# Three shared score banks and spread entry loads in an attention and mixture-of-experts layer

**Profiler page.** How to read it: one execution, slowest core, us unless ns; L and a number is a source line. 1 busy time by engine, 2 the same in 40 slices (tenths; PEclk the granted TensorE clock), 3 DMA queues, 4 the chain that set the end, 5 groups by cost and what they waited for, 6 DMA issues and landing times.

```text
span 2551.4 us, 37133 instructions; the slowest of 8 cores (2540.6 to 2551.4 us)
## 1 busy us (share of the span) xinstructions
PE 2419.3 (95%) x11860; PEld 1054.8 (41%) x11860; DVE 1445.5 (57%) x2411; ACT 1351.8 (53%) x1603; POOL 135.4 (5%) x142
## 2 busy tenths in 40 slices
PE   2999997899999999999999989999999999999999
PEld 0333442344444444444444434444444444444444
DVE  3555573555555555555555676666666555556656
ACT  2433432699999999999999972131311112111111
POOL 3000011000000000000000000000000000000000
PEclk8999998899999999999999999999999999999999
DMA  9332325524242424242323234445444466466454
GB/s 193 102 100 91 101 82 148 175 76 108 76 109 76 109 76 109 76 109 75 103 74 92 76 50 63 75 81 97 79 79 75 74 142 104 75 92 94 75 90 100
DMA packets 188349, 240.91 MB, mean 94 GB/s; under 512 B 9634, under 2 KB 142050, under 8 KB 186116
## 3 DMA queue, kind: packets, MB, share of 16 engines
q0 software_dynamic: 64784, 98.80, 23.8%
q1 hardware_dynamic: 123380, 139.74, 18.3%
HBM read 257.02 MB, written 63.50 MB: 126 GB/s over the span
## 4 chain that ended last, share of the span: by engine, by line
PE 87%; DVE 4%; DMA 3%; DVEq 3%; ACT 2%; issue 1%; SPq 0%; ACTq 0%
PE SP L421 52%; PE OB L421 14%; PE OA L421 13%; PE PP L421 8%; DMA big<-e_hbm 1%; DVE edgt L795 1%; DVEq L797 1%; DVE big L905 1%; DMA f32c<-brpad 0%; DMA k_hbm<-bfc 0%; ACT f32c L1095 0%; DMA e_hbm<-f32s 0%; DMA bfc<-gate_hbm 0%; DVEq L842 0%; SPq L276 0%
## 5 line engine op out<-in xcount | busy, mean ns | idle before, releaser
L1137 ACT ACTIVATE bfc<-SP 128x1024 bf16<-128x1024 f32 x1024 | 997.1, 1023 | 85.5 <-PE SP L421 73.1
L421 PE MATMUL SP<-big 66*128 66x512 bf16 (+4 forms) x3008 | 784.0, 353 | 9.0 <-ACT bfc L1137 5.5
L421 PE MATMUL SP<-big,f32s 128*128 128x512 bf16 x2880 | 639.6, 380 | 16.1 <-ACT f32c L1095 6.5
L1095 ACT ACTIVATE f32c<-SP 128x512 f32<-128x512 f32 x256 | 152.5, 597 | 666.7 <-PE SP L421 641.4
L421 PEld LDWEIGHTS SP<-big,f32s 128*128 128x128 bf16 x2880 | 280.8, 98 | 359.8 <-issue 25.3
L421 PEld LDWEIGHTS SP<-big 66*128 66x128 bf16 (+1 forms) x3008 | 245.6, 97 | 414.3 <-issue 320.0
L421 PE MATMUL OA<-bfc,f32s 128*128 128x512 bf16 x1024 | 391.5, 382 | 24.6 <-DVE edgt L795 14.0
L421 PE MATMUL OB<-bfc,f32s 128*128 128x512 bf16 x1024 | 389.8, 381 | 6.9 <-DVE edgt L796 6.9
L905 DVE TENSOR_TENSOR big<-f32c,bfc 128x512 bf16<-128x512 f32 x256 | 175.8, 692 | 259.1 <-ACT f32c L1095 244.9
L914 DVE TENSOR_TENSOR x_own<-x_own,SP 128x512 f32<-128x512 f32 x288 | 194.2, 686 | 69.1 <-PE SP L421 67.6
L421 PE MATMUL PP<-big,x_own 128*128 128x512 bf16 x768 | 180.7, 383 | 17.2 <-DVEq L764 17.2
(11 more groups left out here) (145 smaller groups left out, 1800.5 us busy)
## 6 DMA issues: line engine op xcount, KB each, us to landing
f32s<-wupT POOLq DMA_DIRECT2D x36, 1024.0 KB, 14.6
rp_hbm<-f32s SPq DMA_DIRECT2D x32, 1024.0 KB, 4.4
big<-rp_hbm SPq DMA_DIRECT2D x32, 768.0 KB, 5.6
big<-wdnT POOLq DMA_DIRECT2D x18, 1024.0 KB, 10.1
f32s<-wdnT POOLq DMA_DIRECT2D x18, 1024.0 KB, 10.5
big<-q_hbm SPq DMA_DIRECT2D x64, 256.0 KB, 4.7
x_own<-xT SPq DMA_DIRECT2D x4, 2048.0 KB, 11.0
big<-xT SPq DMA_DIRECT2D x4, 2048.0 KB, 9.6
```

The costliest lines, as they stand in the source:

```text
L421: return E.matmul(dst, lhsT, rhs, start=start, stop=stop, skip_group_check=True)
L1095: E.activation(dst, UP[u % 2], AF.Gelu).then_inc(s_u, 1)
L1137: E.activation(pch[c % 4], SP[c % 2][:, :], AF.Exp).then_inc(s_exp, 1)
```

**Timings so far.**

| what | value |
|---|---|
| time, median of 3 | 2551.49 us (2550.34 to 2716.82) |
| profiled execution: its own time | 2552.97 us |
| profiled execution: span of the slowest core | 2551.4 us |
| TensorE busy over the span | 2419.3 us (95%) |
| ScalarE busy over the span | 1351.8 us (53%) |
| exponentials: busy, idle before them | 997.1 us (x1024), 85.5 us |
| VectorE busy over the span | 1445.5 us (57%) |

**Task.**

```python
x = x + attn(layernorm(x)); x = x + ffn(layernorm(x))
# attn, for each head:
content = q @ k.T / 8                     # 4096 x 4096
rp = q @ Wr.T + br                        # 257 position logits for each query
pos = take_along_axis(rp, clip(j - i, -128, 128) + 128)
out = softmax(content + pos) @ v
# ffn: 2 shared experts, 16 routed ones, the top 4 of each token gated
shared = sum_e down_e(gelu(up_e(x)))
routed = sum_e down_e(gelu(up_e(x)) * gate_e)
```

**Modification.**

- A third double bank `SP2` takes the place of `PP`; scores and position logits share the three banks in rotation, the logits in pairs. In the last block two banks rotate and the third holds the statistics.
- The product with V comes three steps behind the scores instead of two; the first one of a block is put off one step; the first sum has its own semaphore.
- The band's six steps are spread over steps 20, 22, ... 30; the position logits of the next block come as four pairs, two steps apart.
- The residual is loaded in eight parts, one at the entry and one in every fourth block; V of the first pair of heads in three parts, the first one while the projections still run.
- The statistics of the second 512 tokens are taken within the last block, with four buffers for squares instead of two; VectorE's finish of block 30 comes after them.
- The first bias rows are worked out in four pieces between V's copies, and the exponential's table is loaded before the first scores.

```diff
+BAND = (20, 22, 24, 26, 28, 30)
 def kc_at(c):
-    return (4 * (c // NKC % 4) + 5 + c % NKC) % NKC
-def rp_step(g):
-    return 2 if g == 0 else (g - 1) * NKC + 12
+    q4, i = 4 * (c // NKC % 4), c % NKC
+    if i in BAND:
+        return (q4 - 1 + BAND.index(i)) % NKC
+    return (q4 + 5 + i - sum(b < i for b in BAND)) % NKC
+def rp_step(g, j):
+    return (2 if g == 0 else 22 if g == 1 else (g - 1) * NKC + 13) + 2 * j
+def score_banks():
+    qk, rp, had, k = {}, {}, [None] * 3, 0
+    for c in range(NG * NKC):
+        n = 3 if c < (NG - 1) * NKC else 2
+        k = k % n
+        qk[c] = (k, had[k])
+        had[k] = ("exp", c)
+        k += 1
+        for g in (0, c // NKC + 1):
+            for j in range(4):
+                if g < NG and rp_step(g, j) == c:
+                    k = k % n
+                    rp[g, j] = (k, had[k])
+                    had[k] = ("rp", g, j)
+                    k += 1
+    return qk, rp, had[2]
...
-    PP = [es.enter_context(nc.psum_tensor("PP0", [128, 512], F32)),
-          es.enter_context(nc.psum_tensor("PP1", [128, 512], F32))]
+    SP.append(es.enter_context(nc.psum_tensor("SP2", [128, 1024], F32)))
+    PP = [SP[2][:, 0:512], SP[2][:, 512:1024]]
...
+    def sync_x_own(E, c):
+        if c:
+            E.wait_ge(d_xo, 16 * c)
+        E.dma_start(out=x_own[:, c * 2048:(c + 1) * 2048],
+                    in_=xT.ap()[c * 128:(c + 1) * 128, 0:2048]).then_inc(d_xo, 16)
...
         sync_e_store(E, 1)
-        E.wait_ge(t_v, 64)
-        for c in range(8):
-            E.dma_start(out=x_own[:, c * 2048:(c + 1) * 2048],
-                        in_=xT.ap()[c * 128:(c + 1) * 128, 0:2048]).then_inc(d_xo, 16)
         sync_e_rows(E, 1)
         sync_pos(E, 0)
+        E.wait_ge(t_v, 64)
+        sync_x_own(E, 0)
...
             sync_e_rows(E, g + 1)
+            if g % 4 == 2 and g < 28:
+                sync_x_own(E, g // 4 + 1)
             sync_pos(E, g + 1)
...
+        E.wait_ge(d_vst[0], 16 * 8)
+        E.wait_ge(d_vst[1], 16 * 8)
+        gpsimd_v_load(E, 0, 0, 16, d_va[0])
...
-        gpsimd_v_load(E, 0, 0, 28)
+        gpsimd_v_load(E, 0, 16, 28, d_va[1])
...
+    def tensor_bank(E, had):
+        if had is not None and had[0] == "exp":
+            E.wait_ge(s_exp, had[1] + 1)
+        elif had is not None:
+            E.wait_ge(v_rp, had[1] * 8 + had[2] * 2 + 2)
+    def tensor_rp(E, g, jr):
+        k, had = rp_bank[g, jr]
+        tensor_bank(E, had)
+        for r in (2 * jr, 2 * jr + 1):
+            j = r % 4
+            mm(E, SP[k][:, r % 2 * 512:r % 2 * 512 + 257],
...
     def tensor_pv(E, c):
+        E.wait_ge(s_exp, c + 1)
...
+            if hh == 0 and i == NKC - 1:
+                r.then_inc(t_oa, 1)
         r.then_inc(t_pv, 1)
...
-            if i == 26:
+            if i == BAND[0]:
                 E.wait_ge(d_pos[g % 2], 16 * (g // 2 + 1))
...
-            if c >= 2:
-                E.wait_ge(s_exp, c - 1)
             tensor_qk(E, c)
...
-            if g == 30 and 20 <= i < 28:
-                if i == 20:
-                    E.wait_ge(v_rp, 8 * NG)
-                tensor_stats2(E, 0, i - 20)
-            if c >= 2:
...
-                tensor_pv(E, c - 2)
+            if g == NG - 1 and 2 <= i < 10:
+                if i == 2:
+                    tensor_bank(E, st_had)
+                tensor_stats2(E, 0, i - 2)
+            if g == NG - 1 and 17 <= i < 25:
+                if i == 17:
+                    E.wait_ge(v_st2, 1)
+                tensor_stats2(E, 1, i - 17)
+            if c >= 3 and not (g and i == 3):
+                if g and i == 4:
+                    tensor_pv(E, c - 4)
+                tensor_pv(E, c - 3)
...
     def vector_out(E, g):
+        E.wait_ge(t_oa, g + 1)
+        E.tensor_copy(osb[0], OA[:, :]).then_inc(v_oa, 1)
         E.wait_ge(t_pv, NKC * (g + 1))
-        E.tensor_copy(osb[0], OA[:, :]).then_inc(v_oa, 1)
         E.tensor_copy(osb[1], OB[:, :]).then_inc(v_ob, 1)
...
         vector_rp(E, NG - 1)
         E.wait_ge(t_qk, 28 * NKC)
-        vector_cast2(E, 0)
+        vector_cast2(E, 0, 0, 4)
+        vector_out(E, NG - 2)
+        vector_cast2(E, 0, 4, 8)
         for k in range(4):
             vector_ln2(E, 0, k)
-        vector_out(E, NG - 2)
+        vector_patch(E, NG - 1)
+        vector_cast2(E, 1, 0, 8)
         for k in range(4, 12):
             vector_ln2(E, 0, k)
-        vector_patch(E, NG - 1)
+        for k in range(4):
+            vector_ln2(E, 1, k)
         vector_finish(E, NG - 2)
-        vector_cast2(E, 1)
         vector_out(E, NG - 1)
-        for k in range(12):
+        for k in range(4, 12):
             vector_ln2(E, 1, k)
...
-            E.activation(pch[c % 4], SP[c % 2][:, :], AF.Exp).then_inc(s_exp, 1)
-            if c == 31 * NKC + 6:
+            E.activation(pch[c % 4], SP[qk_bank[c][0]][:, :], AF.Exp).then_inc(s_exp, 1)
+            if c == (NG - 1) * NKC + 17:
                 scalar_rstd2(E, 0)
+        scalar_rstd2(E, 1)
```

More of the change, by code:

```diff
@@ L165, in build_program @@
     T1e = f32c[:, 2048:3072]
-    BC1e = f32c[:, 3072:3584]
-    BC2e = f32c[:, 3584:4096]
-    xsqe = [rowbf[:, i * 512:(i + 1) * 512] for i in range(2)]
+    BC1e = [f32c[:, 1024:1536] if blk == 1 else f32c[:, 3072:3584] for blk in range(4)]
+    BC2e = [f32c[:, 1536:2048] if blk == 1 else f32c[:, 3584:4096] for blk in range(4)]
+    xsqe = [rowbf[:, i * 512:(i + 1) * 512] for i in range(4)]
     SP = [es.enter_context(nc.psum_tensor("SP0", [128, 1024], F32)),
@@ L173, in build_program @@
     OB = es.enter_context(nc.psum_tensor("OB", [128, 512], F32))
-    PP = [es.enter_context(nc.psum_tensor("PP0", [128, 512], F32)),
-          es.enter_context(nc.psum_tensor("PP1", [128, 512], F32))]
+    SP.append(es.enter_context(nc.psum_tensor("SP2", [128, 1024], F32)))
+    PP = [SP[2][:, 0:512], SP[2][:, 512:1024]]
+    qk_bank, rp_bank, st_had = score_banks()
     OO = [OA, OB]
@@ L198, in build_program @@
     d_v = sems("d_v0 d_v1")
+    d_va = sems("d_va0 d_va1 d_va2")
     d_q = sems("d_q0 d_q1")
@@ L202, in build_program @@
     d_rpw, t_rp, v_rp, v_patch = sems("d_rpw t_rp v_rp v_patch")
-    t_qk, s_exp, t_pv, v_oa, v_ob, v_epf = sems("t_qk s_exp t_pv v_oa v_ob v_epf")
+    t_qk, s_exp, t_pv, t_oa, v_oa, v_ob, v_epf = sems("t_qk s_exp t_pv t_oa v_oa v_ob v_epf")
     d_wrt, d_gst, d_out = sems("d_wrt d_gst d_out")
@@ L345, in gpsimd_k_load, with gpsimd_v_load @@
                         in_=k_hbm.ap()[ch, hh * 64:(hh + 1) * 64, :]).then_inc(d_k[ch % 2], 16)
-    def gpsimd_v_load(E, ch, lo, hi):
+    def gpsimd_v_load(E, ch, lo, hi, sem):
         va = vaug[ch % 2].rearrange("p (k c) -> p k c", c=192)
@@ L352, in gpsimd_v_load @@
                                     [[D, 128], [128 * D, hi - lo], [1, 64]])
-                        ).then_inc(d_v[ch % 2], 16)
+                        ).then_inc(sem, 16)
     def gpsimd_program(E):
@@ L383, in gpsimd_program @@
         E.wait_ge(d_vst[1], 16 * 16)
-        gpsimd_v_load(E, 0, 28, 32)
+        gpsimd_v_load(E, 0, 28, 32, d_va[2])
         for i in range(4):
@@ L393, in gpsimd_program @@
             gpsimd_k_load(E, ch)
-            gpsimd_v_load(E, ch, 0, 32)
+            gpsimd_v_load(E, ch, 0, 32, d_v[ch % 2])
         for th in range(2):
@@ L450, in tensor_stats @@
         mm(E, OB[:, :], mean_bf[:, :], xsq[c % 2], c == 0, c == 7).then_inc(t_sq, 1)
[L452 to L460, removed]
+    def tensor_bank(E, had):
[9 more added lines that the diff above has]
+            mm(E, SP[k][:, r % 2 * 512:r % 2 * 512 + 257],
+               qaug[g % 2][r // 4][0:68, VB * 512 + j * 128:VB * 512 + (j + 1) * 128],
+               wraug[0:68, 128:385], True, True).then_inc(t_rp, 1)
     def tensor_qk(E, c):
@@ L465, in tensor_qk @@
         spans = q_spans(qblk, kc)
+        k, had = qk_bank[c]
+        tensor_bank(E, had)
         for hh in range(2):
             k_t = kaug[(g // 4) % 2][hh][0:66, kc * 128:(kc + 1) * 128]
-            bank = SP[c % 2][:, hh * 512:(hh + 1) * 512]
+            bank = SP[k][:, hh * 512:(hh + 1) * 512]
             for lo, hi, v in spans:
@@ L481, in tensor_pv @@
         g, i, kc = c // NKC, c % NKC, kc_at(c)
-        va = vaug[(g // 4) % 2]
+        E.wait_ge(s_exp, c + 1)
+        ch = g // 4
+        va = vaug[ch % 2]
+        if c < NKC and kc in (5, 16, 31):
+            E.wait_ge(d_va[(5, 16, 31).index(kc)], 32)
+        if c % (4 * NKC) == 0 and ch:
+            E.wait_ge(d_v[ch % 2], 32 * ((ch + 1) // 2))
         for hh in range(2):
@@ L493, in tensor_stats2 @@
         E.wait_ge(v_c2 if blk < 2 else s_c2, n % 16 + 1)
-        mm(E, PP[0][:, :], mean_bf[:, :],
+        mm(E, PP[0], mean_bf[:, :],
            xln2[blk // 2][:, c * 1024 + blk % 2 * 512:c * 1024 + blk % 2 * 512 + 512],
@@ L497, in tensor_stats2 @@
         E.wait_ge(v_q2 if blk < 2 else s_q2, n % 16 + 1)
-        mm(E, PP[1][:, :], mean_bf[:, :], xsqe[c % 2], c == 0, c == 7).then_inc(t_s2, 1)
```

(102 more changed lines are left out.)

**After the run.** Run time went down by 0.83%.

The changed kernel takes 2532.35 us (2528.71 to 2535.24), 0.9917 of before, with a 95% interval of 0.9905 to 0.9929: about 21 us faster (2553.0 us before and 2532.2 after, on the mean of the executions), where 57 us had been forecast.
Where the 22 us of the cores' mean span went is read from the starts of the exponentials: the first one of each block, and the end of the last one, averaged over the eight cores of the two traces (us).

What follows compares the result with a forecast made beforehand. ScalarE's exponential and TensorE were taken to bound the attention's steps together. From 2551 us, 21 for the entry, 34 for the blocks and 2 for the end came off, giving 2494 us, range 2465 to 2535.

Steps and rivals of the forecast that it cites:

- The banks were to give 34 us: In the attention's blocks, a third bank lets TensorE run ahead: 1.1 us less a block over some 31 blocks, 34 us.
- The entry gives 21 us: At the attention's entry, TensorE's waits for V (10.2 us) and bias rows (9.9 us) go: 21 us less with other terms.
- 5 us for a better clock: At the entry, a stretch granted a clock of 0.74 was to gain 5 us once both waits went.
- 4 us for the first band: At the entry, the first band, at step 20 instead of 26, should wait some 4 us for its position logits.
- A block takes 31.4 us: In the attention, a block of 32 steps falls from 32.5 to 31.4 us, copy allowance for three logit pairs included.
- a floor of 30.2 us: In the attention's blocks, exponentials with scores ready follow each other at 0.943 us, 30.2 us a block.
- 0.4 us for each of three pairs: In each block, allowance for VectorE's 2.0 us copy of a logit pair against TensorE's 1.9 us to the next pair.
- The chance of a slower kernel: In the blocks, each of three pairs holds TensorE 2.0 us: 36.2 us a block, about 2643 us; chance of slower 0.04.
- The end gives 2 us: At the end, statistics leave the path but VectorE's finish moves behind the attention: 2 us less.

**Why the prediction was right in direction and wrong in size.**

**The main cause.** The change gains at the attention's entry and gives the gain in its blocks back. With the entry's loads put back and the three banks kept, the kernel took 0.9999 of before; so without the spread loads nothing is left of the 21 us. The banks were to give 34 us and gave 3.4 us over 28 blocks, because the position logits, which now share the banks and come two steps apart, wait in TensorE's order for VectorE to copy the pair before out: 33.3 us in 84 waits. Without VectorE's two edge copies the same kernel took 2487.95 us, 44 us less, while in the kernel before, where the logits had banks of their own, leaving them out changed nothing (1.0009).

**"The entry gives 21 us": the mechanism was right, the size too large.** The sum was 10.2 and 9.9 us of waits, 5 us for a better clock, less 4 us for the first band. Both waits went, and block 0 fell from 58.5 to 44.0 us. But the two were read from the slowest core; on the mean of the eight they were 15.9 us. The 4 us for the first band's position logits, now needed at step 20 instead of 26, were 8.5 us on the slowest core, where VectorE could take them only 8.7 us after their load's issue, and 4.8 us on the mean. New waits for the next block's query and bias rows, 1.8 us on the mean, fell into block 1, which became 2.6 us longer. In all, TensorE waited 11.1 us less in these two blocks and they became 11.9 us shorter, so that hardly 1 us was left for the clock.

**"A block takes 31.4 us": this is the step that failed.** A block took 32.56 us. The forecast had two terms, and both were too small. The first was a floor of 30.2 us, 32 times the 0.943 us of four exponentials with their scores ready. It leaves out the steps in which TensorE has more to do. With the edge copies left out, and hardly a wait left, a block took 30.99 us, with both engines at work (ScalarE busy 195.5 of 200 us): 0.8 us more. The starts in that trace (slowest core, medians over blocks 2 to 28) show which of the two holds it: in 22 of the 32 steps an exponential starts 0.90 to 0.92 us after the one before, so ScalarE's own pace rules; in the other ten it takes 0.94 to 1.17 us, and in nine of these, the steps behind a pair of logits and those of the band, the exponential starts 0.15 us after the last matmul of its scores, so TensorE holds it. The second term was 0.4 us for each of three pairs. TensorE did wait about that, 1.19 us a block; but the block lost 32.56 - 30.99 = 1.57 us, because the pair that waits also holds up the scores behind it, and ScalarE had nothing left to work on (it waited 1.87 us a block). A saving of 1.1 us a block was a difference of two numbers of about 32; 0.8 and 0.4 us of error, against 0.2 us by which the block before had been read too short, left 0.1 of it.

**Why the copies were free before and not after.** Before, one logit came in each step and TensorE waited for the copy two logits back, so a copy of 1.0 us had a step of 1.0 us to itself. After, each pair falls on the bank of the pair before, which must be copied whole, 2.0 us, first, and a cycle of matmul, two copies and the way back takes 2.38 us against two steps of 1.90 us. The first pair also meets VectorE still at the last block's finish, so that cycle took 3.07 us. With the pairs three steps apart and the patch moved out of the way, the waits fell to 5.3 us and the kernel to about 2502 us, with all work done.

**The chance of a slower kernel** was put on each pair holding TensorE for a whole copy of 2.0 us, 2643 us in all. The waits stayed at 0.2 to 1.0 us each, so that case was far off.

**"The end gives 2 us".** It gave 5.8 us: block 30 lost its statistics (-4.6), block 31 took on both sets (+3.1), and after the last exponential 4.3 us went. No run took these apart.

**What to carry to other kernels.**

When a buffer is added to a rotation and something else is moved into it, price the new tenant's whole cycle (write, read out by the slower engine, signal back) against the time until its turn comes again, not its work alone; here 2.38 us against 1.90 us took back nearly all that the buffer gave. Take the floor of a step from a stretch in which all engines work at once, since a saving that is the difference of two large numbers is lost with a 3% error in either. And when a stage is moved later on an engine that works in order, follow what it now stands in front of: with the pairs three steps apart the patch of 1.5 us had to wait for its later load, held up the finish behind it, and blocks of up to 38.1 us came of it; with the patch behind the finish such blocks took 31.5 us, but for those that waited for bias rows.

**What was not expected of the hardware.**

A busy TensorE was no sign of a full one. Before, it counted as busy 195.76 of 200 us for 197 exponentials; with the copies left out of the changed kernel it was busy 196.10 us for 209, 6% more. The Trainium skill, Perfetto Trace Analysis, "Identifying the Most-Contended Engine", says that matmul busy time is not a good measure of how near a kernel is to the roofline, and to use the share of peak FLOP/s and the sum of the weight loads' times instead. The traces agree on the weight loads: on the mean of the cores their times in these 200 us add up to 101.6 us before, 101.9 in the changed kernel at the same pace, and 106.4 with the copies left out. The busy time in the windows above, a union, does not show it as well: it was 86.03, 92.18 and 96.10 us, and rose by 6 us where the pace had not changed.

A short wait in mid-stream was often followed by a lower clock. In the kernel with the pairs three steps apart, behind a wait of 2.09 us TensorE's granted clock, 1.00 until then, was 0.68 over the next 16 us, so part of them at 1.2 instead of 2.4 GHz, and score matmuls took 1.06 us a pair instead of 0.59. Of the 55 waits of 2.0 to 3.9 us in the middle of that run, on all cores, 47 were followed by 0.68 to 0.89 over the next 16 us, and eight by 1.00. In the changed kernel the waits for the copies, of up to 1.0 us, left it at 1.00.

VectorE's order decided where a wait fell. The Trainium skill, PSUM — Partial Sum Buffer, "Engine vs sequencer instructions", calls the queues of ScalarE, VectorE and GpSimd strictly first in, first out; the traces agree: the patch that waited 1.76 us for its load held up the finish and the copies behind it, none of which needed that load.
